# FFN terms placed in the tails of two attentions, weight rounding on another engine, row masks after their scores

**Profile.** One profiled execution on the slowest core, in us unless ns is written; L12 is line 12 of the kernel. 1 busy time (PEld: TensorE's weight loads), 2 busy tenths in 40 slices (PEclk: granted clock), 3 DMA queues, 4 the chain that ended last, 5 costly groups with the idle time before them and its releaser, 6 DMA issues. The chain is left out here.

```text
span 2555.5 us, 49342 instructions
## 1 busy us (share of the span) xinstructions
PE 2491.3 (97%) x16764; PEld 2091.3 (82%) x16764; DVE 1818.9 (71%) x3918; ACT 1389.5 (54%) x2455; POOL 402.5 (16%) x329
## 2 busy tenths in 40 slices
PE   7999999999999999999999999999999999999999
PEld 6865554888888888888888888888877888888888
DVE  6778885576776776777767777777776767667673
ACT  5426667555555555555556555555555555555553
POOL 0032000011221221320101101011001122122120
PEclk9999999999999999999999999999999999999999
DMA  4064440000000000000000000000000000000000
GB/s 168 9 157 69 61 75 6 30 34 3 31 33 1 32 33 0 21 21 1 22 2 21 22 1 21 1 21 22 1 34 16 19 34 33 1 33 33 0 8 26
DMA packets 19644, 73.79 MB, mean 29 GB/s; under 512 B 3856, under 2 KB 8720, under 8 KB 16144
## 3 DMA queue, kind: packets, MB, share of 16 engines
q1 hardware_dynamic: 18448, 71.65, 9.9%
q0 software_dynamic: 1024, 0.13, 0.0%
HBM read 61.02 MB, written 10.49 MB: 28 GB/s over the span
## 5 line engine op out<-in xcount | busy, mean ns | idle before, releaser
L391 PEld LDWEIGHTS ps<-w,hid 128*128 128x128 f32 x5376 | 699.3, 191 | 57.5 <-DVE rb L472 13.6
L391 PE MATMUL ps<-w,hid 128*128 128x256 f32 x5376 | 719.8, 284 | 2.1 <-DVE rb L472 1.5
L356 PE MATMUL ps<-xT,w 128*128 (+1 forms) x2688 | 704.3, 398 | 2.8 <-ACT xT L417 2.8
L556 DVE TENSOR_TENSOR hid<-gel,hid 128x512 fp32r<-128x512 f32 x448 | 404.5, 913 | 335.8 <-ACT hid L432 327.2
L426 ACT ACTIVATE gel<-ps,b 128x512 f32<-128x512 f32 x448 | 306.9, 685 | 550.7 <-issue 541.5
L356 PEld LDWEIGHTS ps<-xT,w 128*128 128x128 f32 x2688 | 478.8, 190 | 81.3 <-issue 3.2
L432 ACT ACTIVATE hid<-gel 128x512 fp32r<-128x512 f32 x448 | 272.9, 622 | 0.0
L941 PE MATMUL ps<-pT,v_sb 128*128 128x512 f32 (+3 forms) x1152 | 261.8, 358 | 2.8 <-DVE pT L1065 2.8
L915 PE MATMUL ps<-k_sb,q_sb 128*128 128x512 f32 (+3 forms) x1152 | 251.5, 352 | 0.6 <-DVE q_sb L1083 0.5
L1054 DVE TENSOR_REDUCE negmax<-ps 128x1 f32<-128x128 f32 (+7 forms) x256 | 192.1, 751 | 76.0 <-PE ps L918 74.7
L1015 ACT ACTIVATE pT<-ps 128x512 fp32r<-128x512 f32 (+3 forms) x384 | 178.8, 489 | 104.0 <-PE ps L928 103.8
(11 more groups left out here) (148 smaller groups left out, 2854.8 us busy)
## 6 DMA issues: line engine op xcount, KB each, us to landing
wraw<-in_wffn SPq DMA_DIRECT2D x12, 2048.0 KB, 7.5
wraw<-in_w_a SPq DMA_DIRECT2D x8, 1280.0 KB, 5.5
qk_dram<-rope_hl SPq DMA_DIRECT2D x16, 512.0 KB, 3.9
xT<-qk_dram SPq DMA_DIRECT2D x48, 128.0 KB, 5.5
x<-in_x SPq DMA_DIRECT2D x4, 512.0 KB, 8.0
xb<-in_wffn SPq DMA_DIRECT2D x2, 1024.0 KB, 7.0
rot<-in_rot SPq DMA_DIRECT2D x1, 2048.0 KB, 15.5
xb<-in_wffn SPq DMA_DIRECT2D x1, 2048.0 KB, 14.7
```

The source lines that it names most:

```text
L356: last = nc.tensor.matmul(ps[:, HPS + j % 4, :], w[par][:, wp, 0, k * HIDDEN + j * PART:k * HIDDEN + (j + 1) * PART], xT[:, xp, k, bass.ds ...
L391: last = nc.tensor.matmul(y_ps[:, t, :], hid[:, hp, j % 4, t * PART:(t + 1) * PART], w[par][:, wp, 1, j * DIM:(j + 1) * DIM], start=j == 0 ...
L556: nc.vector.tensor_tensor(hid[:, 1, j % 4, :], gel[:, j % 4, :], hid[:, 0, j % 4, :].bitcast(f32), ALU.subtract).then_inc(low_done, 1)
```

**Timings so far.**

| | us |
|---|---|
| median of 3 runs | 2559.39 (2556.53 to 2559.65) |
| profiled execution | 2557.57, span 2555.5 |
| TensorE matmul (PE) busy | 2491.3 (97%) |
| TensorE weight load (PEld) busy | 2091.3 (82%) |
| VectorE (DVE) busy | 1818.9 (71%) |
| ScalarE (ACT) busy | 1389.5 (54%) |
| GpSimd (POOL) busy | 402.5 (16%) |

**Computes.**

```python
x = x + 0.5 * ffn0(layernorm(x))     # 256 -> 1024 -> 256, exact GELU
x = x + attn0(layernorm(x))          # 16 heads of 16, rotary, causal softmax
x = x + 0.5 * ffn0(layernorm(x))
x = x + 0.5 * ffn1(x)                # 6 blocks: gelu(x W1 + b1) W2 + b2 + x, layernorm between
x = x + attn1(x)                     # 16 query heads of 128, 4 key/value heads, causal
x = x + 0.5 * ffn1(x)
return x
```

**Patch.** Five things are done. (1) Seven terms of the first three hidden tiles of FFN phase 1 are issued by TensorE inside the first attention's tail (`F`), and six terms of phase 3 inside the second's. Their banks get the term order `HIGH_FIRST`, and `mm1` leaves out what was taken. (2) The high parts of phase 1's first weights (`H`) go from ScalarE's `entry_high` to VectorE's `weight_high`. (3) The early turns of the second attention's last group take the places of the value turns (`w`) in place of those of the key projections (`k`). (4) One part of the early norm moves from the second maximum of the third head to its seventh. (5) Where a row step of the first attention has one block and lies on the diagonal, its two mask matmuls come after its score matmul, not before it; row steps of two blocks keep theirs in front.

```diff
+        HIGH_FIRST = ((0, 0), (0, 1), (1, 0))
+        TAKEN = {1: [(0, 0), (0, 1), (0, 2), (1, 0), (1, 1), (1, 2), (2, 0)], 3: [(0, 0), (0, 1), (1, 0), (1, 1), (2, 0), (2, 1)]}
+
+        def pe_terms(pe, p, at, j, terms, parts):
+            g, s, c, blk, par, kind = at
+            for n in terms:
+                wp, xp = parts[n]
+                if n == 0:
+                    wait(pe, gelu_done, HT * g + j + 1 - 4)
+                if p.k == 0 and (c, j) == (0, 0) and xp == 1:
+                    pe.wait_ge(xT_ready, 1)
+                for k in range(KD):
+                    last = nc.tensor.matmul(
+                        ps[:, HPS + j % 4, :],
+                        w[par][:, wp, 0, k * HIDDEN + j * PART:k * HIDDEN + (j + 1) * PART],
+                        xT[:, xp, k, bass.ds(c * CHUNK, CHUNK)], start=n == 0 and k == 0,
+                        stop=n == len(parts) - 1 and k == KD - 1)
+                if n == len(parts) - 1:
+                    last.then_inc(hid_ready, 1)
...
             def mm1(j):
...
+                if (0 if begin else p.k) in TAKEN and opening and c == 0:
+                    pe_terms(pe, p, at, j, [n for n in range(len(PARTS)) if (j, n) not in TAKEN[p.k]], HIGH_FIRST)
+                else:
+                    pe_terms(pe, p, at, j, range(len(PARTS)), ((1, 0), (0, 0), (0, 1)) if begin and j == 0 else PARTS)
...
-                    if item == "k" and closing is not None and head - 1 - closing in EARLY_AT:
-                        todo.append(("n", head - 1, 2 * (head - 1 - closing - EARLY_AT[0]) + int(word.strip("'k"))))
+                    if item == "w" and closing is not None and head - 1 - closing in EARLY_AT:
+                        todo.append(("n", head - 1, 2 * (head - 1 - closing - EARLY_AT[0]) + int(word.strip("'w"))))
...
         def closing_items(e, engine):
             p = phase(3)
+            if engine == "pe":
+                def fill(terms):
+                    if terms[0] == 0:
+                        e.wait_ge(exp_done, QT * GROUP * GROUPS)
+                        e.wait_ge(misc_free, uses(GROUPS - 1, "n", 2, 3) + 1)
+                        e.wait_ge(w_high, 4 * p.n0 + 2)
+                    for n in terms:
+                        j, term = TAKEN[3][n]
+                        pe_terms(e, p, opening_step(p), j, (term,), HIGH_FIRST)
+                return {("m", 3, 10): lambda: fill((0, 1)), ("wo", 3, 2): lambda: fill((2, 3, 4)),
+                        ("wo", 3, 3): lambda: fill((5,))}
...
-                        ("low", 0, 8): norm[4], ("max", 1, 1): norm[5], ("max", 2, 1): norm[6]}
+                        ("low", 0, 8): norm[4], ("max", 1, 1): norm[5], ("max", 2, 6): norm[6]}
...
             while lagging:
+                todo += [("F", n) for n in range(0, 2)]
                 context()
+            todo += [("F", n) for n in range(2, 4)]
             for i in sorted(late):
+                if late[i][0][0] == "O":
+                    todo += [("F", n) for n in range(4, len(TAKEN[1])) if ("F", n) not in todo]
                 todo += late[i]
...
-                for n in range(len(blocks) if diagonal else 0):
-                    for part in range(2):
-                        causal(a, dst[:, (n + 1) * width - PART:(n + 1) * width], 0, part, n == 0 and part == 0)
+                def masks(n):
+                    for part in range(2 if diagonal else 0):
+                        last = causal(a, dst[:, (n + 1) * width - PART:(n + 1) * width], 0, part,
+                                      n == 0 and part == 0 if together else None)
+                    return last
+
+                if together:
+                    for n in range(len(blocks)):
+                        masks(n)
                 for n, (qt, kc) in enumerate(blocks):
                     last = nc.tensor.matmul(dst[:, n * width:(n + 1) * width],
                                             QK[g % 4][0][stack, p, qt * PART:(qt + 1) * PART],
                                             QK[g % 4][1][stack, p, kc * CHUNK:kc * CHUNK + width],
-                                            start=not diagonal, stop=n == len(blocks) - 1,
-                                            skip_group_check=diagonal)
+                                            start=not together, stop=together or not diagonal,
+                                            skip_group_check=together)
+                if diagonal and not together:
+                    last = masks(0)
                 last.then_inc(ring_ready, 1)
...
+            def fill(n):
+                p = phase(1)
+                if n == 0:
+                    pe.wait_ge(w_split, 4 * p.n0 + 2)
+                    pe.wait_ge(ring_free, RING.index(("R", 0, 1)) + 1)
+                    pe.wait_ge(t_exp, 2 * len(TILE_STEPS) * GROUPS)
+                j, term = TAKEN[1][n]
+                pe_terms(pe, p, opening_step(p), j, (term,), HIGH_FIRST)
+
-            run_a0(dict(R=turn_early, S=second_tail, ...
+            run_a0(dict(F=fill, R=turn_early, S=second_tail, ...
...
-            run_a0(dict(R=high_early, H=lambda q: entry_high(act, phase(1), (q,)),
+            run_a0(dict(R=high_early,
...
+            def weight_high(q):
+                dve.wait_ge(w_loaded, 16 * (phase(1).n0 + 1))
+                nc.vector.tensor_copy(quarter(w[phase(1).n0 % 2][:, 0], q), quarter(entry_raw(phase(1)), q))\
+                    .then_inc(w_high, 1)
+
-            run_a0(dict(Z=..., Y=begin_next, ...
+            run_a0(dict(H=weight_high, Z=..., Y=begin_next, ...
```

More of the change, by code:

```diff
@@ L333, in pe_transpose_first, with opening_step @@
             last.then_inc(tr_ready, 1)
+        HIGH_FIRST = ((0, 0), (0, 1), (1, 0))
[16 more added lines that the diff above has]
+                    last.then_inc(hid_ready, 1)
+        def opening_step(p):
+            return p.g0, p.s0, 0, 0, p.n0 % 2, "last" if p.blocks == 1 else "inner"
         def pe_step(pe, p, at, prev):
@@ L1573, in turn_early @@
                 last.then_inc(ring_ready, 1)
-            run_a0(dict(R=turn_early, S=second_tail, Q=piece_begin, P=piece, V=values, G=lambda: pe_transpose_chunk(pe, tail(phase(0))[1], YPS),
+            def fill(n):
[6 more added lines that the diff above has]
+                pe_terms(pe, p, opening_step(p), j, (term,), HIGH_FIRST)
+            run_a0(dict(F=fill, R=turn_early, S=second_tail, Q=piece_begin, P=piece, V=values, G=lambda: pe_transpose_chunk(pe, tail(phase(0))[1], YPS),
                         U=rows, T=tiles, A=weighted, N=turn_maxima, C=turn_context, E=turn_back, O=output))
@@ L1727, in dve_attend_a0 @@
             dve.wait_ge(att_tab, 16)
-            run_a0(dict(Z=lambda q: entry_low(dve, nc.vector, phase(1), (q,)), Y=begin_next, R=low_early, S=lambda: dve_take(dve, p, at), P=piece, L=lambda k: norm[k](),
+            def weight_high(q):
+                dve.wait_ge(w_loaded, 16 * (phase(1).n0 + 1))
+                nc.vector.tensor_copy(quarter(w[phase(1).n0 % 2][:, 0], q), quarter(entry_raw(phase(1)), q))\
+                    .then_inc(w_high, 1)
+            run_a0(dict(H=weight_high, Z=lambda q: entry_low(dve, nc.vector, phase(1), (q,)), Y=begin_next, R=low_early, S=lambda: dve_take(dve, p, at), P=piece, L=lambda k: norm[k](),
                         G=lambda: dve_low_input(dve, at[1], at[2]), U=rows, J=join_maxima, N=low_maxima, C=normalise, E=low_context, O=output))
```

**Predicted.** The prediction took TensorE to bound the kernel (2491.3 of 2555.5 us busy), except at the two ends of attention where the change acts. Its terms 3 + 4 + 2 + 1 = 10 us led to 2549 us, range 2541 to 2556.

**After the run.** Change in run time: -0.57%.

The changed kernel takes 2546.3 us (median of 20 runs, 2543.61 to 2555.65) against 2559.68 us of the kernel before in the same comparison (20 runs, 2555.61 to 2579.97). The ratio is 0.9943, 95% interval 0.9926 to 0.996. The profiled execution took 2546.1 us, its span is 2544.0 us. The lowest times differ by 12.0 us (2555.61 and 2543.61).

The account below looks back on a forecast made before the run.

Parts of the forecast that it names:

- Weight rounding off ScalarE: First attention's last head group: four FFN weight roundings go to VectorE, 4.4 us leave ScalarE, which sets the pace; counted 3 us.
- Fills in the first attention's tail: Seven FFN terms, 3.4 us, go into 3.17 us of TensorE gaps, and the first GELU can start earlier; counted 4 us.
- The step with the clock: First attention's output projection: with the gaps gone the clock should stay up; its 24 matmuls have up to 1.2 us to lose.
- Fills at the second attention's end: Six terms, 2.9 us, go into gaps and before a product; GELU table load and first hidden tile end last; counted 2.
- Moved turns: Turns moved to later places should end about 1 us of waits for their bank; counted 1 us.
- Masks behind their scores: Same matmuls on 64 pairs, a few hundredths of a microsecond each either way; counted 0.
- The strongest way to slower: Masks can't run beside the other half's score: 0.2 us more on each of 64 pairs, ending at 2562 us; slower 0.06.

**Why the prediction was right, and where its terms were off.**

**The outcome.** The forecast was 2549 us with a range of 2541 to 2556, from four gains of 3, 4, 2 and 1 us at the ends of two attentions; measured were 2546.3 us against 2559.68, a ratio of 0.9943 (0.9926 to 0.996).

**The main cause** is that TensorE no longer stands still at the ends of the two attentions. Undone one at a time in the changed kernel, the parts cost, by the traces: the moved turns, with the norm's part that goes with them, 4.6 us, the seven FFN terms in the first attention's tail 3.75, the weight rounding on VectorE 2.4 at its place, the six terms at the second attention's end 2.05. That makes 12.8 us. Against it stand 1.1 us for the masks and about 2.1 us lost in the second attention's loop, which leaves 9.6. The two traces differ by 11.4 us and the lowest times by 12.0. Of the rest, 0.7 us lie behind the second attention and are gone as well with the rounding back on ScalarE; 0.9 lie in the first 140 us, where nothing was edited, and what remains is falls of the clock, which the two executions had at different places.

**Luck in the sum.** The sum of 10 us stands against 9.6 from these parts, but only because errors cancel: the turns gave 3.6 us more than counted, while masks and loop took 3.2 us for which the sum had nothing, and the weight rounding gave 0.6 less.

**What bounds it.** The prediction read the kernel as bound by TensorE except at two places. That was right in the main: TensorE's work is the same (16764 matmuls in both profiles), 16.4 us of gains lie at the ends of the attentions against 1.6 elsewhere, and from 460 to 1200 us nothing changes.

**Weight rounding off ScalarE, counted as 3 us.** Put back on ScalarE it cost 2.4 us, of which 1.7 appear before any fall of the clock. The mechanism was right: 4.4 us leave an engine that sets the pace, and less than that arrives, probably since TensorE is the next to set it. What the prediction had at nothing, without a reason, is a cost elsewhere: in the second attention's loop the changed kernel loses 2.2 us in six steps of 0.36 to 0.39, always before the same VectorE instruction. Of the eight kernels measured, the five with the rounding on VectorE have the steps in their traces and the three with it on ScalarE have none; putting it back alone removed them. By that trace the move is worth 2.4 us at its place, less 2.1 in the loop, and 1.1 more behind it, 1.4 in all, the same as the lowest times give (2545.01 us with the rounding put back, 2543.61 without).

**Fills in the first attention's tail, counted as 4 us.** Taking them out cost 3.75 us. The step with the clock was wrong in its reason: the prediction expected up to 1.2 us of this from the output projection's clock, but without the fills, with all three gaps of 0.81, 0.90 and 1.46 us back, the 24 projection matmuls took 3.10 us at full clock. The 1.2 does not come out of its row either: at the mean clock of 0.83 that it had read, which is that of the 20 us from 420 on, 4.60 us would lose 0.8, and 1.5 were lost in that execution. The same three gaps are in three traces, and the projection took 4.60, 5.46 and 3.10 us behind them, so the gaps do not bring the clock down in each execution. What filled the sum in place of the clock is that all 3.2 us of idle time were used; the rest may be the GELU's table load, which at 449.3 us and not 456.0 ran ahead of the projection.

**Fills at the second attention's end, counted as 2 us.** 2.05 us measured. That table load, GELU and hidden tile would then end last agrees with the profile: TensorE waits 1.73 us before the first second-layer product and starts it 0.1 us after the hidden tile is done; with the fills taken out it did not wait.

**Moved turns, counted as 1 us: the mis-sized term.** Put back at their old places, together with the part of the norm that goes with them, they cost 4.6 us with the clock up. Two turns of a chunk share one bank with the projections. At the old places, a turn waited 0.49 us and the query projection behind it 1.50 us until VectorE had emptied the bank, twice: 4.0 us of idle TensorE, all named in the profile's waits as TensorE waiting for the remainder of xT. The prediction named the mechanism, but its 1 us is a quarter of these four waits. In the execution profiled of the kernel before, the clock fell at just that place, and the projection took 2.73 us, not 1.64; the two traces therefore differ there by 6.0 us.

**Masks behind their scores, counted as 0.** They cost 1.1 us (with the masks first again the trace gained 1.05 us, and alone in the kernel before the new order lost 1.35). That is 0.016 to 0.021 us on each of 64 pairs, "a few hundredths either way" as said. The strongest way to slower, 0.2 us on each pair by score matmuls that can no longer run beside each other, was ten times too dear.

**Left open.** In some executions TensorE runs at half clock for a long stretch from about 202 us on. It cost 6 to 17 us in the four traces that have it; the profiled executions of the two kernels compared have none. Masks behind their scores seem to shorten it (with them alone no execution of 12 above 2571.8 us, where 11 of 23 of the kernel before took 2575.8 us or more); that was not separated further. The Trainium skill, "TensorE: Matmul & The Clock Gate", section "What's actually happening", puts it that "the default state is throttled, and activity releases the throttle". The traces agree in part: half clock follows the three gaps of the first attention's tail in two of three traces. They do not bear it out at 202 us, where TensorE is busy in 24.61 of 25 us at a mean clock of 0.53. Open too is what delays VectorE in the second attention's loop. The profile counts 94 packets on the instruction queue q14 in the five kernels with the steps and 99 in the three without, so that the loading of instructions is a candidate, which no run separates.

**What to carry to other kernels.**

At the seam between two stages, look for work of the next stage that needs nothing from the last steps of this one, and issue it in the round trips; then ask what the next stage's first result waits for, because table load and first activation soon end last. Add up the rows of a wait by what released it (here four waits on one shared bank, 4.0 us) before giving a term a small size. Where executions differ by the clock, judge an edit by the starts of the same instructions in two traces on either side of it, not by two whole times. Then follow the two traces past the places that were edited: here 2 us of the gain were lost again in a loop 800 us later that no edit touched.

**What the runs showed of the hardware.**

- A stretch at half clock can last 48 us with TensorE's records showing it busy for 47.67 of them. It began 7 to 9 us after the last projection matmul of the first attention, among score tiles and rows, in four of the eight profiled executions; it cost 17 us there, 9 us where it lasted 24 and 6 to 7 where it lasted 17.
- The same rounding of 128x1024 fp32 values took VectorE 0.69 us and ScalarE 1.09, while VectorE's subtraction of that size takes 1.21. The Trainium skill, "VectorE: DVE Perf Modes", section "The perf-mode tier table", lists the fp32 copy in SBUF at twice the rate of the fp32 operation on two tensors; the ratio of 1.75 here is in line with it.
- A loop that no edit touched took 2 us more in all five traces whose kernel rounds the weights on VectorE, some 800 us earlier, than in the three that round on ScalarE: at the same six places VectorE starts an instruction 0.36 to 0.39 us later. The cause is not shown.
